# Two low-weight products behind the others in a set's first tile, and a token sum ahead of GpSimd's wait for the largest logit

### What is the reference?

```python
# x: [2, 1024, 256]
hidden = relu(x @ (wi + 2 * common_wi_b @ common_wi_a + 2 * experts_wi_b[e] @ experts_wi_a[e]).T)
y = hidden @ (wo + 2 * common_wo_b @ common_wo_a + 2 * experts_wo_b[e] @ experts_wo_a[e]).T
probs = softmax(y.mean(axis=1) @ gate_w)            # [2, 8]
top_w, top_i = top_k(probs, 2); top_w /= top_w.sum()
out = 0
for e in range(8):
    hmid = gelu(y @ w1[e] + b1[e])                  # 256 -> 1024
    out += combine[:, e] * (hmid @ w2[e] + b2[e])   # 1024 -> 256
return x + out
```

### What was edited?

In a set's first tile, the plain up product and the down product each consist of two products (`kd` 0 and 1) of three matmuls. Before, the order was high, high, wait, low, and then high, high, low. Now it is high, high, high, high, wait, low, low. The up products of the sets with seven products stay as they are. In set 5, GpSimd makes the token sum (1, 0) ahead of its wait for `s_nmax` instead of behind `up_low(6)`.

```diff
                 elif q == 5:
                     logit_terms(0)
                     term_low(0)
+                    token_sum(1, 0)
                     eng.wait_ge(s_nmax, 1)
                     up_low(6)
-                    token_sum(1, 0)
                     token_sum(1, 1)
                     down_low(5)
...
+            def lows_last(low_ready, *products):
+                for out, (w_h, _), (a_h, a_l), start, _ in products:
+                    eng.matmul(out, w_h, a_h, start=start, stop=False)
+                    eng.matmul(out, w_h, a_l, start=False, stop=False)
+                eng.wait_ge(*low_ready)
+                for out, (_, w_l), (a_h, _), _, stop in products:
+                    ins = eng.matmul(out, w_l, a_h, start=False, stop=stop)
+                return ins
...
             def plain_tile(q, j):
-                for kd in range(KD):
-                    ins = up_product(q, kd * 2 + f, kd * NT + t, j, kd == 0, kd == KD - 1,
-                                     first_low(q) if j + kd == 0 else None)
+                halves = [(kd * 2 + f, kd * NT + t, kd == 0, kd == KD - 1) for kd in range(KD)]
+                if j == 0:
+                    ins = lows_last(first_low(q), *((hid_ps[:, j, :], *up_operands(q, w, a), start, stop)
+                                                    for w, a, start, stop in halves))
+                else:
+                    for w, a, start, stop in halves:
+                        ins = up_product(q, w, a, j, start, stop)
                 ins.then_inc(s_up, 1)
...
-                for kd in range(KD):
-                    ins = down_pair(q, j, kd, (s_down_lo, q + 1) if j + kd == 0 else None)
+                if j == 0:
+                    ins = lows_last((s_down_lo, q + 1), *(down_operands(q, j, kd) for kd in range(KD)))
+                else:
+                    for kd in range(KD):
+                        ins = down_pair(q, j, kd)
                 ins.then_inc(s_down, 1)
```

More of the change, by code:

```diff
@@ L767, in three, with up_operands @@
                 return eng.matmul(out, w_l, a_h, start=False, stop=stop, skip_group_check=onto)
+            def lows_last(low_ready, *products):
[6 more added lines that the diff above has]
+                return ins
+            def up_operands(q, w, a):
+                b, n = seq_of(q), q % NU
+                return (up_hi[:, n, block(w)], up_lo[:, n, block(w)]), (act_hi[:, b, a, :], act_lo[:, b, a, :])
             def up_product(q, w, a, bank, start, stop, low_ready=None, onto=False):
-                b, n = seq_of(q), q % NU
-                return three(hid_ps[:, bank, :], (up_hi[:, n, block(w)], up_lo[:, n, block(w)]),
-                             (act_hi[:, b, a, :], act_lo[:, b, a, :]), start, stop, low_ready, onto)
+                return three(hid_ps[:, bank, :], *up_operands(q, w, a), start, stop, low_ready, onto)
             def bank_free(q, bank):
@@ L827, in one_of_seven, with down_operands @@
                            onto=not start).then_inc(s_up, 1)
-            def down_pair(q, j, kd, low_ready=None):
+            def down_operands(q, j, kd):
                 f, t = tiles(q)[j]
@@ L835, in down_pair @@
                 ends = q in GROUP_LAST or (q == NSET - 2 and (kd, t) == ENDS[-1])
-                return three(out_ps[:, bank, :], (down_hi[:, n, cols], down_lo[:, n, cols]),
-                             (hid_hi[:, j, :], hid_lo[:, j, :]), q in GROUP_FIRST and j == mine[0],
-                             ends and j == mine[1], low_ready)
+                return (out_ps[:, bank, :], (down_hi[:, n, cols], down_lo[:, n, cols]),
+                        (hid_hi[:, j, :], hid_lo[:, j, :]), q in GROUP_FIRST and j == mine[0], ends and j == mine[1])
+            def down_pair(q, j, kd):
+                return three(*down_operands(q, j, kd))
             def last_half(n):
```

### What did one profiled run look like?

The page is one execution under the profiler, slowest core; times in us unless marked ns, Lnnn a source line. Parts: engine busy times, 40 slices in busy tenths (PEclk is TensorE's granted clock), DMA queues, the critical chain, the costliest instruction groups (busy, mean ns, idle before and its releaser), DMA issues.

```text
span 265.1 us, 3631 instructions
## 1 busy us (share of the span) xinstructions
PE 260.9 (98%) x1153; PEld 212.3 (80%) x1153; DVE 174.7 (66%) x287; ACT 175.3 (66%) x280; POOL 165.2 (62%) x199
## 2 busy tenths in 40 slices
PE   8999999999999999999999999999999999999995
PEld 2778888888787878888888888888888888888884
DVE  0783767385997936667595767657866566665665
ACT  2757464558625379988986887676677676775650
POOL 2176998964958978798539999466366366331100
PEclk9999999999999999999999999999999999999999
DMA  5996120201042012202202112202102206000004
GB/s 190 368 351 215 42 79 0 84 1 40 0 122 79 8 73 80 82 6 74 83 0 57 31 74 79 80 0 81 66 16 79 70 12 199 0 0 0 2 1 158
DMA packets 11139, 19.76 MB, mean 75 GB/s; under 512 B 2000, under 2 KB 2256, under 8 KB 10992
## 3 DMA queue, kind: packets, MB, share of 16 engines
q1 hardware_dynamic: 10544, 18.61, 21.9%
q10 hardware_dynamic: 576, 0.92, 1.0%
HBM read 17.43 MB, written 2.10 MB: 74 GB/s over the span
## 4 chain that ended last, share of the span: by engine, by line
PE 98%; DVE 0%; issue 0%
PE out_ps L767 16%; PE out_ps L763 16%; PE out_ps L764 16%; PE hid_ps L763 14%; PE hid_ps L764 14%; PE hid_ps L767 14%; PE hid_ps L964 2%; PE hid_ps L803 1%; PE out_ps L893 1%; PE hid_ps L807 1%; PE hid_ps L811 1%; PE hid_ps L915 1%; PE hid_ps L905 1%; DVE x_sb L1276 0%; DVE y_sb L1164 0%
## 5 line engine op out<-in xcount | busy, mean ns | idle before, releaser
L413 POOL TENSOR_TENSOR up_lo<-up_raw,up_hi 128x512 fp32r<-128x512 f32 x42 | 54.4, 1313 | 37.0 <-ACT up_hi L578 34.0
L767 PE MATMUL out_ps<-hid_hi,down_lo 128*128 128x512 f32 x190 | 74.2, 390 | 0.0
L763 PE MATMUL out_ps<-hid_hi,down_hi 128*128 128x512 f32 x190 | 74.1, 390 | 0.0
L764 PE MATMUL out_ps<-hid_lo,down_hi 128*128 128x512 f32 x190 | 74.0, 389 | 0.0
L763 PE MATMUL hid_ps<-act_hi,up_hi 128*128 128x512 f32 x165 | 64.6, 392 | 0.0
L764 PE MATMUL hid_ps<-act_lo,up_hi 128*128 128x512 f32 x165 | 64.3, 390 | 0.0
L767 PE MATMUL hid_ps<-act_hi,up_lo 128*128 128x512 f32 x165 | 64.2, 389 | 0.0
L610 ACT ACTIVATE hid_ps<-hid_ps,bias_sb 128x512 f32<-128x512 f32 x64 | 42.2, 659 | 28.9 <-DVE hid_ps L1085 17.8
L1059 DVE SCALAR_TENSOR_TENSOR hid_lo<-hid_ps,mix,hid_hi 128x512 fp32r<-128x512 f32 x64 | 47.8, 747 | 20.2 <-ACT hid_hi L624 19.6
L419 POOL TENSOR_TENSOR down_lo<-down_raw,down_hi 128x512 fp32r<-128x512 f32 x24 | 31.9, 1328 | 33.2 <-ACT down_hi L588 33.2
L624 ACT ACTIVATE hid_hi<-hid_ps,mix 128x512 fp32r<-128x512 f32 x64 | 44.1, 689 | 5.0 <-ACT hid_ps L610 0.4
(11 more groups left out here) (98 smaller groups left out, 245.1 us busy)
## 6 DMA issues: line engine op xcount, KB each, us to landing
up_raw<-in_w SPq DMA_DIRECT2D x16, 256.0 KB, 2.8
down_raw<-in_w SPq DMA_DIRECT2D x16, 256.0 KB, 2.7
lora_raw<-in_lora SPq DMA_DIRECT2D x10, 256.0 KB, 4.3
down_raw<-in_woT SPq DMA_DIRECT2D x8, 256.0 KB, 3.4
up_raw<-in_wiT SPq DMA_DIRECT2D x7, 256.0 KB, 4.3
outT<-x_sb SPq DMA_DIRECT2D x6, 256.0 KB, 3.5
x_sb<-in_x1T SPq DMA_DIRECT2D x1, 1024.0 KB, 7.9
x_sb<-in_x0bT SPq DMA_DIRECT2D x1, 512.0 KB, 3.8
```

What stands on the lines that cost most here:

```text
L413: ins = eng.tensor_tensor(up_lo[:, n, cols], up_raw[:, n, cols], f32(up_hi[:, n, cols]), ALU.subtract)
L763: eng.matmul(out, w_h, a_h, start=start, stop=False, skip_group_check=onto)
L764: eng.matmul(out, w_h, a_l, start=False, stop=False, skip_group_check=onto)
L767: return eng.matmul(out, w_l, a_h, start=False, stop=stop, skip_group_check=onto)
```

### What were the times without the change?

| | |
|---|---|
| time, median of 3 (lowest, highest) | 267.04 us (266.35, 267.37) |
| the profiled execution: its own time, its span | 266.88 us, 265.1 us |
| TensorE matmuls busy | 260.9 us, 98% |
| weight loads busy | 212.3 us, 80% |
| VectorE, ScalarE, GpSimd busy | 66%, 66%, 62% |
| granted TensorE clock | 1.00 |

### Faster or slower?

Change in run time: -0.23%.

| | before | after |
|---|---|---|
| time, median (lowest, highest) of 22 runs each | 266.73 us (265.85, 267.37) | 266.12 us (265.34, 266.74) |
| ratio to before, 95% interval | | 0.9977 (0.9967 to 0.9988) |
| profiled execution: its time, its span | 266.88, 265.1 us | 266.57, 264.8 us |
| TensorE matmuls busy | 260.9 us | 260.6 us |
| VectorE, ScalarE, GpSimd busy | 174.7, 175.3, 165.2 us | 173.9, 175.4, 165.4 us |

The change makes the kernel 0.2% faster, about 0.6 us.

A forecast was written before the change was run, and what follows sets the result against it. TensorE, busy in 98% of the span, was taken as the bound. 0.30 + 0.11 = 0.4 us from two stalls, plus at most 0.2 us from two others, off 267.04 us gave 266.5 us, range 265.6 to 267.3.

The forecast's parts named there:

- TensorE bounds the kernel, only its idle time can be won: Whole kernel: TensorE is busy in 98% of the span, products keep number and shape, so only its small idle time can go.
- Two stalls at `down_lo` are worth 0.30 + 0.11 = 0.4 us: TensorE's waits for GpSimd's `down_lo` at 72.66 and 83.31 us (0.46 and 0.28 us) lose 0.30 and 0.11 us of pace.
- Two more matmuls ahead of the wait cover each stall: Down product: putting both low-weight products last gives the wait for `down_lo` two more matmuls, 0.46 us, enough for each stall.
- The token sum fits into GpSimd's idle time: GpSimd, set 5: the token sum fits the 2.80 us idle ahead of 66.30, freeing 1.28 us on the way to `down_lo`.
- The choice of experts may come earlier too, so that the gain is not taken back: VectorE's choice, with a 1.02 us instruction beside `down_lo`, may come earlier, so GpSimd's chain from 75.56 keeps the gain; unpriced.
- The short stalls near 93 and 96 us may shrink by 0.2 us: Two short TensorE stalls that hang on VectorE's and GpSimd's chains could shrink, for an estimated 0.2 us at most.
- The early stall: The early wait of TensorE for `down_lo`: idle 0.18 us at most, a LoRA factor's wait soon follows; given nothing.
- the up product's order: Up product: no row shows a wait for `up_lo`, so its new order should give nothing.
- The sum: Whole kernel: 0.4 us from the two later stalls plus at most 0.2 us near 93 and 96: 0.4 to 0.6 us.

### Why was the prediction right in size, and wrong in which part earns it?

**The outcome and its main cause.** The kernel became 0.23% faster (ratio 0.9977, 0.9967 to 0.9988), about 0.6 us. The moved token sum is the cause, and it does two things. It brings GpSimd's low part `down_lo` to TensorE earlier in sets 5 and 6, so that TensorE no longer stalls there and leads by 0.53 us ahead of set 8 (all leads here are counted from a common zero, the LoRA product behind the first tiles). And it lets TensorE keep that lead: GpSimd's 1.3 us `down_lo` of set 5 no longer runs beside the tiny VectorE instruction that writes `key` in the choice of experts (1.02 us before, 0.23 us after), GpSimd, which waits for the choice, starts its next work 0.6 us earlier, and set 8, which waits for a VectorE instruction that in turn waits for GpSimd, starts 0.51 us earlier. With the token sum moved alone, the time from the common zero to the last matmul was 247.55 us, as with the whole change (247.58), against 248.05 before. With the new order alone it was 247.88 us, and the timed ratio was 1.0014 (1.0001 to 1.0026). The timed ratio of the token sum alone, 0.9993 (0.9979 to 1.0006), does not by itself tell it from no change.

**TensorE bounds the kernel, only its idle time can be won.** Right: it starts a matmul about every 0.23 us before and after, and the profiled spans differ by 0.3 us.

**Two stalls at `down_lo` are worth 0.30 + 0.11 = 0.4 us.** The places were right and the sizes near: in the trace of the whole change TensorE leads by 0.37 us behind the first and by 0.53 us behind the second. What failed was to count them as won without a reckoning of the chain behind them, which takes them back unless it moves too. With the new order alone both are gone too and TensorE leads by 0.42 us, but it then idles ahead of set 8, 0.56 us at the weight load where the whole change has 0.33, and 0.17 us are left. There it waits for VectorE's last low part of the activations: in every kernel here where it waits, set 8's first matmul starts 0.25 or 0.26 us behind the end of that instruction. VectorE waits in turn for GpSimd beside it. A kernel with `down_lo` of set 5 put ahead of the second token sum had no stall at the first place either, and took 1.3 us more, as TensorE waited for the copy `r_sb` instead.

**Two more matmuls ahead of the wait cover each stall.** They do, but as the reason for the gain this is the step that failed. The prediction let the new order cover the stalls and named the 1.28 us that the token sum frees ahead of `down_lo` only beside it; those suffice without the new order, and the new order without them kept 0.17 us. With the token sum moved alone, the only wait for `down_lo` left is the early one of 0.18 us at 17 us, and the end is the same, 247.55 against 247.58 us.

**The token sum fits into GpSimd's idle time.** Right: it ran from 63.64 to 64.94, and GpSimd's wait for the largest logit ended at 66.48, the same 0.2 us later than before by which that execution began later.

**The choice of experts may come earlier too, so that the gain is not taken back.** Right, and it came to more than the prediction made of it. It named the 1.02 us instruction beside `down_lo` as a guard for the sum and gave the guard no price. With the stalls gone and the choice as late as before, 0.17 of 0.42 us were kept; with the choice earlier, 0.50 of 0.52. The earlier choice without the stalls gone was not run. The rows put little on it: ahead of and in set 8's first tile the kernel before spent 0.61 us on two steps where 0.46 is usual, so it could have won some 0.15 us there (an estimate). One subtraction more on GpSimd in set 6 of the kernel after (1.77 us) cost 1.84 us at the end, so GpSimd had no slack there.

**The short stalls near 93 and 96 us may shrink by 0.2 us.** They did not: the starts ahead of set 8 are 0.30 us apart before and 0.32 after. The one near 93 is the gate. With VectorE's last three subtractions halved and GpSimd's sums for set 9 made earlier, on top of the new order alone (which leaves wrong values in the other halves), both were gone and the time from the common zero was 247.40 us, 0.65 less than before; that kernel's timed ratio was 0.9982 (0.9968 to 0.9997).

**The early stall gives nothing, and the up product's order neither.** Borne out by the traces: TensorE's matmuls are 0.19 to 0.20 us later after than before both at 14 us and at 21 us, on either side of the early stall and of the first reordered tiles. The up product's order was not run by itself.

**The sum.** 0.4 to 0.6 us was forecast, 0.6 was measured, and 0.47 stands in the traces. That the sum came out is in part luck: set 8 opened 0.51 us earlier, about as much as TensorE had lost at the stalls ahead of it (0.53 us), and nothing in the prediction made the two agree.

What stays open: the new order alone has 0.17 us less in its trace than before, and a timed ratio just above 1. The start of an execution varies by about 1 us between the traces, which is more than either effect; the runs do not show how the starts of the timed executions, which have no trace, fell. Each kernel has one trace, so the leads of 0.17 and 0.5 us rest on one execution each.

### What carries over to other kernels?

A stall of the bounding engine is worth its length only if nothing later waits for another engine's chain: before adding up stalls, follow the helper engine's chain from the moved instruction to the next point where the bounding engine waits for it, and ask whether that chain moves. Look for small instructions on a serial chain that end together with a neighbour's large one, and move the large one. When a change has two parts, run each alone before giving one of them the credit: here either part took the same two stalls away, and only one kept the time. Where starts vary, set traces against each other from a common instruction, not from the span's start.

### What did the runs show of the hardware?

VectorE and GpSimd held each other up here when VectorE's instruction had its inputs in SBUF. A VectorE instruction of 128 x 8 with two inputs in SBUF took 0.23 us alone and 1.02 us beside a GpSimd subtraction, and ended 0.04 us behind it (72.64 and 72.60). A 128 x 512 subtraction on VectorE took 0.68 us alone and up to 1.78 us, a 128 x 256 one 1.51 us; GpSimd's own went from 1.29 to 1.74 us. The Trainium skill says in "SBUF — State Buffer", section "Who interferes with whom", that a VectorE instruction with two SBUF inputs contends with a GpSimd instruction that reads SBUF; it calls the ports that they share an exclusive lock and says that the order of issue decides who blocks. The traces agree: the short instruction started 0.31 us behind GpSimd's (71.62 and 71.31) and its length is what was left of the long one's. VectorE instructions with one input in PSUM kept their length beside GpSimd: the five that start from 67.51 to 70.08 us in the kernel before took 0.68 to 0.70 us each, while GpSimd worked from 66.30 to 71.35. The 128 x 8 instruction ahead of `key`, with one tensor and one scalar for each partition, both in SBUF, also ended with GpSimd's in both traces (0.52 and 0.74 us long); how long it is alone, no run shows.

What follows for a chain of such instructions is that its end moves less than its start: starting VectorE's three subtractions 0.43 us earlier ended them only 0.17 us earlier.
